# Storing the output of the last stage from ScalarE, two tiles at a time

**Profiler page.** The page is one execution under the profiler, slowest core; times in us unless marked ns, Lnnn a source line. Parts: engine busy times, 40 slices in busy tenths (PEclk is TensorE's granted clock), DMA queues, the critical chain, the costliest instruction groups (busy, mean ns, idle before and its releaser), DMA issues.

```text
span 1756.3 us, 43979 instructions
## 1 busy us (share of the span) xinstructions
PE 1543.9 (88%) x14968; PEld 1244.4 (71%) x14968; DVE 1334.7 (76%) x2901; ACT 1095.4 (62%) x3516; POOL 1093.3 (62%) x1111
## 2 busy tenths in 40 slices
PE   7999999999999999989968777998985179999966
PEld 6888888888888888866647663565654179998955
DVE  6889999989899989876624444788876258887876
ACT  5888888888888888843325544555551056666610
POOL 5676667676766676746735564657777736666642
PEclk9999999999999999989989987999995589999989
DMA  8400000000000000021245435112223955554456
GB/s 240 129 13 20 20 21 20 20 20 17 14 20 20 20 20 20 8 97 71 87 147 171 142 112 168 49 59 82 77 71 114 321 169 162 164 160 144 130 202 277
DMA packets 103082, 167.67 MB, mean 95 GB/s; under 512 B 20223, under 2 KB 75980, under 8 KB 102480
## 3 DMA queue, kind: packets, MB, share of 16 engines
q1 hardware_dynamic: 77136, 105.37, 19.6%
q0 software_dynamic: 22272, 56.15, 8.7%
q10 hardware_dynamic: 3456, 3.34, 0.6%
HBM read 95.31 MB, written 75.76 MB: 97 GB/s over the span
## 4 chain that ended last, share of the span: by engine, by line
PE 66%; issue 10%; DVE 8%; POOL 7%; DMA 2%; SPq 2%; another core or an unknown queue 2%; ACT 1%; ACTq 1%; DVEq 0%; POOLq 0%
PE layers_banks L321 14%; PE layers_banks L292 13%; PE layers_banks L307 9%; PE layers_banks L888 8%; PE layers_banks L899 5%; PE layers_banks L275 3%; PE layers_banks L281 3%; POOL l_rows_in L1180 3%; PE layers_banks L1270 3%; POOL l_by_token L1008 2%; PE layers_banks L876 2%; PE layers_banks L1283 1%; PE layers_banks L2159 1%; DMA l_rows_in<-layers_arena,l_routing_group_slots 1%
## 5 line engine op out<-in xcount | busy, mean ns | idle before, releaser
L466 POOL TENSOR_TENSOR w_down<-w_down,layers_arena 128x1024 f32<-128x1024 f32 x256 | 483.8, 1895 | 233.1 <-DVE layers_arena L420 232.1
L387 ACT ACTIVATE w_down<-layers_banks,layers_arena 128x256 f32<-128x256 f32 x1024 | 469.5, 499 | 2.4 <-DVE layers_arena L414 2.4
L1008 POOL DMA_INDIRECT l_by_token<-layers_arena x240 | 244.1, 1017 | 189.9 <-issue 112.8
L425 DVE COPY w_down<-layers_banks 128x1024 f32<-128x1024 f32 x256 | 312.3, 1220 | 40.9 <-PE layers_banks L307 36.6
L414 DVE TENSOR_REDUCE layers_arena<-layers_banks 128x4 f32<-128x1024 f32 x256 | 309.5, 1209 | 26.8 <-PE layers_banks L292 26.6
L292 PE MATMUL layers_banks<-layers_arena 64*128 64x256 f32 x2048 | 279.7, 385 | 1.8 <-ACT w_down L387 1.1
L321 PE MATMUL layers_banks<-w_down,layers_arena 128*64 128x256 f32 x2048 | 250.5, 386 | 1.6 <-DVE w_down L425 1.3
L387 ACT ACTIVATION_READ_ACCUMULATOR w_down<-layers_banks,layers_arena 128x1 f32 x1024 | 238.1, 233 | 0.0
L888 PE MATMUL layers_banks<-layers_arena 128*128 128x128 f32 x1600 | 206.4, 282 | 26.1 <-ACT layers_arena L931 20.5
L1180 POOL DMA_INDIRECT l_rows_in<-layers_arena,l_routing_group_slots x192 | 191.0, 995 | 57.6 <-issue 45.6
L307 PEld LDWEIGHTS layers_banks<-ident,w_down 64*128 64x128 f32 x4096 | 169.3, 138 | 77.2 <-issue 71.5
(11 more groups left out here) (227 smaller groups left out, 2567.2 us busy)
## 6 DMA issues: line engine op xcount, KB each, us to landing
layers_arena<-l_rows_in SPq DMA_DIRECT2D x240, 136.0 KB
weights<-l_by_token SPq DMA_DIRECT2D x32, 512.0 KB, 9.5
layers_arena<-in_ctx SPq DMA_DIRECT2D x64, 128.0 KB, 2.8
layers_arena<-l_by_token SPq DMA_DIRECT2D x32, 256.0 KB, 2.7
weights<-in_w_gu SPq DMA_DIRECT2D x16, 512.0 KB
l_rows_in<-zeros SPq DMA_DIRECT2D x1, 4352.0 KB
x_sb<-in_x SPq DMA_DIRECT2D x32, 128.0 KB, 2.5
w_down<-in_w_down SPq DMA_DIRECT2D x1, 4096.0 KB
```

The costliest lines, as they stand in the source:

```text
L387: last = nc.scalar.activation(prob[:, n % 4, c, :], ps_s[:, n % 2, c, :], ACT.Exp, bias=negmax[:, n % 2, c:c + 1], accum_out=sums[:, n % 2 ...
L425: nc.vector.tensor_copy(prob_t[:, n // 2 % 2, n % 2, :, :, :].rearrange("p k c (d s) -> p d (k c) s", d=2), ps_t[:, :, :, :].rearrange("p ...
L466: nc.gpsimd.tensor_tensor(prob[:, n % 4, :, :], prob[:, n % 4, :, :], rsum[:, n % 2, :].unsqueeze(2).to_broadcast([P, 4, A_N]), ALU.mult). ...
L1008: pool.indirect_dma_start(m.by_token, bass.IndirectOffsetOnAxis(ap=place, axis=0), outs[:, r % OUTS, b, :], None, bounds_check=T * m.K - 1 ...
```

**Starting point.**

| what | value |
|---|---|
| time, median of 3 runs | 1711.27 us (1706.15 to 1711.58) |
| span of the profiled execution | 1756.3 us |
| busy in the whole span: TensorE / VectorE / ScalarE / GpSimd | 88% / 76% / 62% / 62% |
| the last stage's loads | from 1689.07 us of the span |
| issue of the last store | 1744.92 us of the span |

**Computes.**

```python
    outs = jax.lax.ragged_dot(activated, w_down, group_sizes) + b_down[gid]
    inv = jnp.argsort(order)
    outs = outs[inv].reshape(-1, K, Hh)
    y = jnp.sum(outs * topk_weight[..., None], axis=1).astype(x.dtype)
    ...
x = x + _L1_ffn_ref(_layernorm(x, axis=-1), ...)
return x
```

**Modification.** The 32 stores of one tile, issued by GpSimd, become 16 stores of two tiles, issued by ScalarE once both tiles are ready. The copy of a group's expert weights comes in ScalarE's program ahead of the stores of the first tiles of the group before it. ScalarE, not GpSimd, now waits for the stores at the end.

```diff
     @block.scalar
     def _(act):
         act.wait_ge(cleared, 1)
-        for g in range(NG):
+
+        def copy_weights(g):
             act.wait_ge(we_t_made, g + 1)
             if g > 1:
                 act.wait_ge(summed, GT * (g - 1))
             nc.scalar.activation(by_expert_t[0:E, g % 2, :, :], ps_t[0:E, :, :], ACT.Copy).then_inc(we_t_ready, 1)
+
+        copy_weights(0)
+        for t in range(NT):
+            if t % 2 == 1:
+                act.wait_ge(used, t + 1)
+                act.dma_start(out[(t - 1) * P:(t + 1) * P, :].rearrange("(j p) h -> p j h", j=2), sb["x"][:, t - 1:t + 1, :])                   .then_inc(stored, 16)
+            if t % GT == 0 and t // GT + 1 < NG:
+                copy_weights(t // GT + 1)
+        act.wait_ge(stored, 8 * NT)
...
-    @block.gpsimd
-    def _(pool):
-        for t in range(NT):
-            pool.wait_ge(used, t + 1)
-            pool.dma_start(out[t * P:(t + 1) * P, :], sb["x"][:, t, :]).then_inc(stored, 16)
-        pool.wait_ge(stored, 16 * NT)
```

**Outcome.** New time over old: 0.9961, so close to no change.

| | median | runs | range |
|---|---|---|---|
| before | 1711.47 us | 8 | 1706.15 to 1712.68 |
| after | 1704.17 us | 8 | 1700.80 to 1707.67 |

The ratio is 0.9961, 95% interval 0.9951 to 0.9970: the kernel became 7 us faster, clear of the 0.3% line in the middle and just about on it at the upper end of the interval.

What follows compares the result with a forecast made beforehand. VectorE, with DMA close behind, was to bound the last stage until loads end, then TensorE; issues off the chain saved nothing, the last landing moved -0.2 to +0.7 us, the rest stayed: 1711.5 us, range 1705.5 to 1714.5.

Steps and rivals of the forecast that it cites:

- the chain: Last stage, last six tiles: TensorE sets the pace at 1.29 us a tile, and the store of tile 31 closes it.
- ScalarE has room for 16 of them: Last stage: ScalarE idles 5.8 us before a copy, which is wanted only some 2.6 us after its transposes.
- the loads have enough margin: Last stage: eight-tile ring is 12.5 us long, a load lands after 9.5 us, so a 0.6 us store of 256 KB fits.
- a landing 0.2 us sooner to 0.7 us later: Kernel's end: ScalarE starts the last store some 0.2 us sooner, but 128 KB more is 0.3 us at 419 GB/s.
- the term for what follows the last landing: Kernel's end: the stretch from 1746.9 us to the span's end at 1756.3 us should stay.
- a few us: After the last landing: amount that goes if part of that stretch is GpSimd closing its queue.
- The strongest way to a slower time: Last stage: bursts of larger stores each delay a load VectorE waits for by 0.6 us, 16 times, giving 1721 us.
- the first limit: Last stage until the loads end: VectorE sets the pace, busy for 7.51 of 8 us.
- the second: Last stage while loads run: the DMA engines, moving 419 GB/s, are close to limiting the stage too.

**Why the prediction was wrong.**

The forecast was 1711.5 us, with a range of 1705.5 to 1714.5 us and a chance of 0.74 for a difference within 0.3%. Measured were 1704.17 us, below the range.

**The main cause.** GpSimd ends its program with a drain, an instruction that holds the final barrier until it is over. In the kernel before it starts once GpSimd's last store has landed and takes 7.585 us, with every other engine done and the barrier waiting. After the change GpSimd issues nothing in the last stage, and its drain starts over 60 us before the end and is hidden. From the last addition to the end of the span it is 11.7 us before and 3.9 us after. That is 7.8 us less, against 7.3 us in the medians.

**What held: nothing moves inside the stage.** It was said that GpSimd's issues lie beside the chain, that ScalarE has room for 16 of them, and that the loads have enough margin. From its first load to its last addition the stage takes 55.6 us before and 55.5 us after. Its 256 KB stores took longer to land (a median of 7.7 us, against 5.3 us for 128 KB), and loads 9.9 us, against 9.5 and 10.0 us in two traces of before.

**What held: the last store is about the same.** Expected was a landing 0.2 us sooner to 0.7 us later; it landed 2.1 us after issue, against 2.0 us, and was issued 0.3 us sooner after the addition. The Trainium skill, "DMA: Bandwidth & Descriptors", section "Rules for kernel authors", says that spreading DMAs over SyncE, ScalarE and GpSimd does not help bandwidth and only saves the issuing engine's time. For the bandwidth the traces agree: the change of the storing engine left the rate at 412 GB/s, against 419 GB/s before. The 7.8 us at the end are no matter of bandwidth.

**What failed: the term for what follows the last landing.** The forecast saw 9.4 us between the landing and the end of the span, and said that it "should stay", which put its change at zero in the sum. It was the largest change of all: 7.6 of the 9.4 us are GpSimd's drain, which left the end, and 1.6 us behind the drains stayed. The forecast did name the right mechanism beside the sum, as "a few us" that go if part of the 9.4 us is GpSimd closing its queue, but gave it no figure, and left all outcomes faster by over 0.3% together a chance of 0.16. The page of the profile lists no drain among its costly instructions. The rows of the line that closes the block show GpSimd's of 7.585 us, begun after all other engines had ended theirs. The strongest way to a slower time that the forecast named, larger stores that delay the loads and 1721 us, wasn't seen.

**How the cause was shown.** With GpSimd's stores sent as 16 pairs and no change of engine the ratio to before was 1.0003 (0.9993 to 1.0012). With 32 single stores by ScalarE it was 0.9960 (0.9946 to 0.9974), all of the gain. With GpSimd doing nothing in the stage but waiting for the last addition, its drain took 4.972 us and the ratio was 0.9969. With only the last pair given back to GpSimd it was 0.9985 (0.9976 to 0.9993). With GpSimd keeping all 32 stores, but draining once ahead of them, the last drain fell to 2.670 us and the ratio to 0.9968 (0.9957 to 0.9980): what counts is how much the last drain has left to do, and not who stores.

**What sets its length.** The last drain took 0.04 us and 0.082 us for each transfer that GpSimd had issued since its drain before: none gave 0.043 us, 8 gave 0.700 us, 32 gave 2.670 us, direct or indirect. With more indirect transfers the length no longer followed the count: 160 and 432 gave 4.951 and 4.972 us, while a drain in mid-kernel with 272 behind it took 3.989 us. Why is open. The kernel before had 432 indirect transfers of earlier stages and 32 stores, which makes its 7.585 us: 2.6 us for the stores and 4.9 us for a backlog of work done long before.

**What to carry to other kernels.**

Look at what each engine does between its last work and the final barrier, drains included; they are in no list of busy time. Where GpSimd issues transfers, it should end its program early, or drain in a stretch where it is idle anyway, so that neither its last transfers nor a backlog of earlier ones is worked off at the end. Here one drain ahead of GpSimd's stores gave some 5 us (ratio 0.9968) without moving a single store, and moving the stores gave 7 us.

**What was unexpected of the hardware.**

- GpSimd's drain takes time even with no data under way: 4.972 us, with the last landing over 50 us past. Up to 32 transfers it took 0.082 us for each.
- The last drain is repeatable to the nanosecond in these traces: 7.585 us in both traces of before, 2.670 us for 32 direct and for 32 indirect transfers.
- The backlog of indirect transfers made about 4.93 us, be there 160 or 432 of them, while 32 direct stores on top still added 2.61 us; a drain in mid-kernel with 272 behind it took 3.989 us.
- A drain in the middle holds GpSimd for its full length: 7.234 us, of which 24 stores make 2.0 and the rest is probably the wait for those on their way. Eight stores went out late after it.
- With VectorE relieved of 0.69 us in every four tiles, loads landed after 11.2 instead of 9.9 us at 411 GB/s, and the stage became at most 0.5 us shorter: the relief of the first limit went mostly into waiting for the second.
